# Order of work at the end of a first stage: pad zeroes, bias rows and absolute values moved between steps

**Profiler page.** How to read it: one execution, slowest core, us unless ns; L and a number is a source line. 1 busy time by engine, 2 the same in 40 slices (tenths; PEclk the granted TensorE clock), 3 DMA queues, 4 the chain that set the end, 5 groups by cost and what they waited for, 6 DMA issues and landing times.

```text
span 1055.2 us, 19249 instructions
## 1 busy us (share of the span) xinstructions
PE 1002.1 (95%) x6232; PEld 862.8 (82%) x6232; DVE 755.7 (72%) x1721; ACT 544.6 (52%) x1493; POOL 188.1 (18%) x270
## 2 busy tenths in 40 slices
PE   6877999998999899989999998999899999999998
PEld 5655677777999789879999988999688888888887
DVE  6877878896888755478888868888485655655544
ACT  4757655533555565567667744665533334334222
POOL 3332201100110232253111111233240000100000
PEclk9988999999999999999999999999999999999999
DMA  7601010001421000000000003444121222122221
GB/s 242 177 13 44 1 13 1 14 7 35 146 64 57 31 3 2 1 1 2 1 0 0 2 14 108 121 119 120 57 81 41 72 76 62 55 78 61 68 64 30
DMA packets 50531, 54.86 MB, mean 52 GB/s; under 512 B 19427, under 2 KB 37677, under 8 KB 49690
## 3 DMA queue, kind: packets, MB, share of 16 engines
q1 hardware_dynamic: 49950, 53.46, 17.2%
q10 hardware_dynamic: 512, 0.52, 0.2%
HBM read 37.84 MB, written 2.58 MB: 38 GB/s over the span
## 4 chain that ended last, share of the span: by engine, by line
PE 50%; DVE 2%; ACT 2%; DMA 1%; issue 0%; PEldq 0%; SPq 0%; DVEq 0%; PEld 0%; ACTq 0%
PE psum L2331 17%; PE psum L2342 9%; PE psum L1603 5%; PE psum L1579 5%; PE psum L1380 3%; PE psum L403 2%; PE psum L1368 2%; PE psum L1589 2%; PE psum L1308 1%; PE psum L1620 1%; PE psum L1359 1%; ACT work L1676 1%; PE psum L2286 0%; DMA zq<-xT_lo 0%; PE psum L1612 0%
## 5 line engine op out<-in xcount | busy, mean ns | idle before, releaser
L328 POOL TENSOR_TENSOR rstd<-ve,mhalf 128x1 f32<-128x1 f32 x114 | 74.4, 653 | 524.0 <-DVE ve L323 523.9
L414 ACT COPY work<-psum 128x256 f32<-128x256 f32 (+2 forms) x241 | 99.5, 438 | 128.3 <-PE psum L403 126.4
L403 PE MATMUL psum<-ident,work 128*128 128x128 f32 (+2 forms) x596 | 99.1, 280 | 6.7 <-DVE work L1536 3.3
L2413 ACT CAST h_hi<-work 128x512 fp32r<-128x512 f32 x68 | 42.3, 622 | 122.2 <-DVE work L2484 95.5
L2474 DVE TENSOR_TENSOR work<-psum,work 128x512 f32<-128x512 f32 x68 | 46.9, 690 | 74.5 <-ACT work L2405 74.3
L2331 PE MATMUL psum<-x_hi,ew_hi 128*128 128x512 f32 (+1 forms) x272 | 86.8, 400 | 0.2
L403 PEld LDWEIGHTS psum<-ident,work 128*128 128x128 f32 (+2 forms) x596 | 70.1, 147 | 19.7 <-DVE work L1536 4.6
L2331 PE MATMUL psum<-x_lo,ew_hi 128*128 128x512 f32 (+1 forms) x272 | 85.3, 395 | 0.0
L2331 PE MATMUL psum<-x_hi,ew_lo 128*128 128x512 f32 (+1 forms) x272 | 84.8, 393 | 0.0
L1676 ACT ACTIVATE work<-psum,small 128x77 f32<-128x77 f32 x256 | 80.6, 350 | 3.8 <-DVE small L1713 3.3
L1842 PE MATMUL psum<-early,work 128*128 128x352 f32 x256 | 80.4, 468 | 1.4 <-ACT zone L644 0.9
(11 more groups left out here) (292 smaller groups left out, 2603.8 us busy)
## 6 DMA issues: line engine op xcount, KB each, us to landing
work<-expert_shares SPq DMA_DIRECT2D x64, 256.0 KB, 3.1
zq<-qT_hi SPq DMA_DIRECT2D x64, 128.0 KB, 3.2
early<-in_experts_in SPq DMA_DIRECT2D x17, 384.0 KB, 3.4
zq<-xT_lo SPq DMA_DIRECT2D x32, 128.0 KB, 3.0
early<-in_W_in SPq DMA_DIRECT2D x2, 1024.0 KB, 5.4
x<-in_x_in SPq DMA_DIRECT2D x3, 512.0 KB, 6.4
out_x<-x SPq DMA_DIRECT2D x3, 512.0 KB, 4.4
early<-in_Wk SPq DMA_DIRECT2D x1, 1024.0 KB, 5.1
```

Source lines behind the costliest of these rows:

```text
L328: pool.tensor_tensor(rstd[:, slot:slot + 1], ve[:, slot:slot + 1], mhalf[:, 0:1], ALU.pow).then_inc(s["rstd_ready"], 1)
L403: last = pe.transpose(dst[0:rows, at:at + n], src, ident[0:n, 0:n])
L414: act.copy(dst, src).then_inc(s["tr_copied"], 1)
```

**Starting point.**

| | us |
|---|---|
| time, median of 3 runs | 1059.67 |
| lowest and highest run | 1057.75, 1059.94 |
| the profiled execution: its own time | 1056.96 |
| the profiled execution: its span | 1055.2 |
| busy: TensorE matmul | 1002.1 (95%) |
| busy: VectorE | 755.7 (72%) |
| busy: ScalarE | 544.6 (52%) |
| busy: GpSimd | 188.1 (18%) |

**Reference program.**

```python
    x = x + jnp.tanh(g_xattn[0]) * _L0_xattn_ref(_layernorm(x, axis=-1), ctx_1024)
    x = x + jnp.tanh(g_ffn[0]) * _L0_ffn_ref(_layernorm(x, axis=-1), L0_ffn_w_gate, L0_ffn_w_up, L0_ffn_w_down)
    ...

        def fp4_quant_dequant(x):
            shape = x.shape
            xb = x.reshape(shape[:-1] + (shape[-1] // BLOCK, BLOCK))
            scale = jnp.max(jnp.abs(xb), axis=-1, keepdims=True) / 6.0
            scale = jnp.maximum(scale, jnp.float32(1e-12))
            xn = xb / scale
            idx = jnp.searchsorted(_MID, jnp.abs(xn))
            q = _GRID[idx] * jnp.sign(xn) * scale
            return q.reshape(shape)
```

**Modification.** GpSimd's zeroing of the pads (`zero_outside`) moves from behind its last step into step 12, ahead of that step's value blocks. ScalarE's cast of the bias rows moves from the end of step 12 to step 14, ahead of the wait for the zeroes, and VectorE's `bias_vector`, which works on the result, from step 13 to step 16, behind the last part of the quantisation. ScalarE's last two absolute values move within their steps: in step 12 behind the first of four evictions of folded keys, in step 15 ahead of the four evictions of values.

```diff
-                for _ in range(FOLDS.get(t, 0)):
+                for i in range(FOLDS.get(t, 0)):
                     unit(take_folded, folds // 8, folds % 8)
                     folds += 1
+                    if t == 12 and i == 0:
+                        quantise_due(t)
                 if t == 14:
+                    act.copy(brow[:], braw).then_inc(q_s["tables"], 1)
                     act.wait_ge(set_s["vp_zero"], 4)
                 for _ in range(VALUES.get(t, 0)):
                     unit(take_wide_values, wide)
...
                 if t == 12:
                     act.wait_ge(ld["bias"], 16)
-                    act.copy(brow[:], braw).then_inc(q_s["tables"], 1)
+            def quantise_due(t):
+
+                for part in part_steps(t):
+                    if part % 4 == 1:
+                        quantise_scalar(act, part // 4)
+
...
+                if t == T - 1:
+                    quantise_due(t)
                 setup_units(t)
-                for part in part_steps(t):
-                    if part % 4 == 1:
-                        quantise_scalar(act, part // 4)
+                if t not in (12, T - 1):
+                    quantise_due(t)
...
-                if t == 13:
+                if t == T:
                     bias_vector(dve)
...
                 if t == 12:
                     pool.wait_ge(ld["masks"], 16 * 5)
+                    pool.wait_ge(set_s["filled"], TURNED_UNITS)
+                    zero_outside(pool, v_even, 1)
+                    for v in v_odd:
+                        zero_outside(pool, v[:, None, :], 0)
                 if t >= 12:
                     for n in range(2):
                         value_blocks(pool, 1, 2 * (t - 12) + n)
-            pool.wait_ge(set_s["filled"], TURNED_UNITS)
-            zero_outside(pool, v_even, 1)
-            for v in v_odd:
-                zero_outside(pool, v[:, None, :], 0)
             lead_pool(pool, f_s[0])
             end_stage(pool, "pool")
```

**Outcome.** New time over old: 0.9934, so faster.

| | before | after |
|---|---|---|
| time, median, us (20 runs each) | 1059.79 | 1052.70 |
| ratio after to before | | 0.9934, 95% interval 0.992 to 0.9949 |
| profiled execution: its own time, us | 1056.96 | 1053.80 |
| profiled execution: span, us | 1055.2 | 1052.0 |

What follows compares the result with a forecast made beforehand. The join of all five engines ending the first stage was taken as the bound, with VectorE's waits on its path; 8.67 us of waits less about 1 us gave 7.7 us, so 1052.0 us, range 1048.8 to 1056.0 (8 in 10).

Steps and rivals of the forecast that it cites:

- The waits lie on the path to the end of the stage: First stage, steps 12 and 16: VectorE's waits for ScalarE's absolute values, 3.36 and 5.31 us, delay the stage's end.
- The bias rows cost the end of the stage 4.2 us at either place: VectorE's list, first stage: the bias rows are only moved and still cost the stage's end 4.2 us, as before.
- no engine was full: First stage, the stretch that the change touches: no engine is busy all the time; no size given.
- The zeroing falls into GpSimd's idle 2.5 us and delays no root: GpSimd, before its root at 57.52: about 2.5 us of zeroing fits into 2.50 us of idle time, delaying no root.
- The sum of 7.7 us: First stage: 8.67 us of waits go, less about 1 us left over, so the stage ends 7.7 us sooner.
- 8.67 us of waits: VectorE, steps 12 and 16: both waits for ScalarE's absolute values, 3.36 and 5.31 us, go.
- about 1 us for what remains of them and for ScalarE: End of the first stage: about 1 us left for remaining waits and for ScalarE, which nearly sets the end too.
- 79.7: End of the first stage: forecast near 79.7 us, where ScalarE's last copy had ended it at 87.45.
- The way in which the time would have risen: End of the first stage: last absolute value stays behind ScalarE's evictions, bias rows behind it add 4.2 us.
- The 1063.5 us: Whole kernel: about 1063.5 us if the last absolute value stays late and the bias rows add 4.2 us.

**Why the time came out as forecast, and which steps of the forecast did not.**

The forecast was 1052.0 us, and 1052.7 us was measured, from 1059.8 us. The main cause is the one that it named: VectorE no longer waits for ScalarE's last two absolute values. Its waits fell from 3.36 and 5.31 us to 0.26 and 0.63 us, 7.78 us together, and the stretch from an instruction ahead of all that moved to the start of the next stage fell from 35.84 to 29.09 us, 6.75 us (one execution of each kernel, as for every stretch below). With the absolute values put back behind the evictions, and the rest of the change kept, the stretch was 34.66 us, 5.57 us longer, and the waits were 1.21 and 5.28 us. The lead of 6.1 us at the start of the second stage was still there 280 us and 540 us later.

TensorE's granted clock, 0.56 from 66 to 72 us and 0.88 from 72 to 80 before, and 1.00 in both with the change, is not what made VectorE's long wait: with the absolute values put back it was 1.00 from 72 to 80, and the wait that ended at 77.74 was 5.28 us, as before. What share it had in the rest of the gain was not separated.

**The waits lie on the path to the end of the stage: right for the whole change, not for this part alone.** With only the absolute values moved, 6.93 us of waits went and the stretch fell by 3.86 us. VectorE was done 3.3 us before ScalarE, which had been held up 2.99 us before its exponential of step 14 and 2.00 us by the zeroes. Counted from the reciprocal of step 10, VectorE was done 6.8 us sooner than before and ScalarE 3.9 us: a wait that goes from one engine is worth what it brings the engine that arrives last.

**The bias rows cost the end of the stage 4.2 us at either place: wrong.** This step failed, and so did the next one. In VectorE's own list they do cost about the same (66.63 to 70.83 before, 75.10 to 78.94 after). But in step 13 they also stood ahead of the row maximum that the exponential of step 14 waits for. That no engine was full, as the forecast had it, did not hold there: VectorE was busy 5.67 of the 6.00 us from 66 to 72. With the bias rows alone put back, that exponential waited 2.98 us, ScalarE ended the stage 2.57 us behind VectorE, and the stretch was 31.44 us in place of 29.09 us. So the bias rows moved last are worth 2.35 us, and without them a third of the gain would be missing.

**The zeroing falls into GpSimd's idle 2.5 us and delays no root: wrong.** The memsets did fit. But VectorE's scaling of 128 x 44 numbers (step 11, beside GpSimd's step 12) took 2.02 us in place of 0.43 us and ended at 57.26, with the last memset (57.22). VectorE's layer-norm statistics came later by that, and so did GpSimd's inverse root that waits for them: it started 7.45 us behind VectorE's reciprocal of step 10, which stands ahead of all that moved, against 5.86 us before (59.72 - 52.27 and 57.52 - 51.66). With the same zeroing one step later the scaling took 0.42 us and the stretch 27.51 us, 1.58 us less; with the zeroing left where it was before, and the rest of the change kept, 28.31 us. Nor did ScalarE need this move for most of its wait for the zeroes: with the zeroing left there it stood 0.69 us for them, in place of 2.54 us before. The Trainium skill, "SBUF — State Buffer", section "Who interferes with whom", says that `tensor_scalar` can enter a two-port mode in which it and a GpSimd instruction exclude each other on a shared pair of ports, the later one being blocked entirely. The trace agrees that the later one stands, and it stood for some 1.6 us. By that rule, taken one GpSimd instruction at a time, the scaling would have gone on at 55.84, where the memset in progress ended; measured, it was held until the last of the six was done, and the measurement decides.

**The sum of 7.7 us: near, by two errors that partly cancel.** It took 8.67 us of waits less about 1 us for what remains of them and for ScalarE. The waits left 0.89 us and ScalarE, done at 80.04 against VectorE's 81.23, cost nothing, so that term stood. The scaling's 1.59 us was missing from the sum, and the bias rows ran some 0.4 us shorter at their new place: 7.78 - 1.59 + 0.4 = 6.6 us against 6.75 us measured, and VectorE ended the stage at 81.23 where 79.7 was forecast. That the time came within 0.7 us of the forecast is in part luck: by the interval of the ratio the gain lies between 5.4 and 8.5 us. That ScalarE was out of the way at all was the bias rows' doing, which the sum had taken for nothing.

The way in which the time would have risen, the last absolute value staying late and the bias rows behind it, did show when the absolute values were put back: the bias rows ran from 80.99 on, and of the 6.75 us only 1.18 us were left, but the time (ratio 0.9975, interval 0.9943 to 1.0008) did not rise. Behind the same evictions the last absolute value still came 4.7 us sooner after the reciprocal of step 10 (24.28 against 28.95 us), as ScalarE no longer stood for the bias rows and the zeroes. The 1063.5 us that the forecast named for this are 0.4 us less than 1059.7 and 4.2 us give.

**What to carry to other kernels.**

Before a wait is counted as gained, ask for every other engine when it would reach the same join, and what holds it up: here VectorE's waits were worth 3.86 us alone and 6.75 us once ScalarE's way was cleared too. Work that nobody waits for belongs behind the instructions that others wait for, even within one engine's list: its cost there is the same, its cost to the engine behind it is not. And an idle gap of GpSimd is not free by its length alone; look at which VectorE instructions run beside it, and move the work by a step where one of them is a scaling between SBUF operands. Here that step was worth 1.58 us of the stretch.

**What the runs showed of the hardware that was not expected.**

A VectorE scaling of 128 x 48 numbers with no GpSimd instruction beside it took 0.19 us. The scaling of 128 x 44 numbers in step 11 took 0.42 to 0.43 us beside GpSimd's two short multiplications, and 2.02 us beside its six memsets. In all three traces with the zeroing in step 12 it is 2.02 us, and in all four with the zeroing elsewhere 0.42 or 0.43 us; in each it ended 0.04 to 0.05 us behind the last of those GpSimd instructions. In the kernel before, where the memsets ran from 73.22 to 75.73, a reciprocal of 44 columns took 0.43 us and an operation on two tensors of 128 x 704 took 0.88 us beside them, the same as the like instructions of steps 11 and 12 with no memset near.

The wait does not always last until a run of memsets is over. In the second stage of the kernel before, GpSimd sets two pieces of 2 x 1024 (0.95 and 1.00 us) without a gap between them, and a scaling of 128 x 60 that began beside the first ended at 111.21, 0.04 us behind the first, while the second was running (timelines of VectorE and GpSimd; the first line is the scaling of 128 x 48):

```profile
43.64 0.19 DVE L794 TENSOR_SCALAR work<-work 128x48 f32<-128x48 f32 x1
...
110.22 1.89 POOL L715 MEMSET zq<- 2x1024 f32 x2
...
110.84 0.37 DVE L794 TENSOR_SCALAR work<-work 128x60 f32<-128x60 f32 x1
```

And in the kernel after, the multiplication that GpSimd began at 57.17, without a gap behind the last of the six memsets, did not hold the scaling further. What lets the scaling in after one memset and not after another stays open.

The bias rows met GpSimd as well. Beside them, in VectorE's step 13, two of GpSimd's multiplications took 2.14 us; with the bias rows moved to step 16 the same two took 0.89 us (before, then after):

```profile
66.50 2.14 POOL L763 TENSOR_TENSOR zone<-zone,pmask 128x160 f32<-128x160 f32 x2
```

```profile
65.64 0.89 POOL L763 TENSOR_TENSOR zone<-zone,pmask 128x160 f32<-128x160 f32 x2
```
